# A pre-norm SSM, top-block feed-forward and attention model: half of the block selection moves into the feed-forward

**Trace summary.** How to read it: one execution, slowest core, us unless ns; L and a number is a source line. 1 busy time by engine, 2 the same in 40 slices (tenths; PEclk the granted TensorE clock), 3 DMA queues, 4 the chain that set the end, 5 groups by cost and what they waited for, 6 DMA issues and landing times. The chain is left out here.

```text
span 2124.1 us, 34964 instructions
## 1 busy us (share of the span) xinstructions
PE 2070.6 (97%) x13464; PEld 1689.6 (80%) x13468; DVE 1596.8 (75%) x1762; ACT 1455.8 (69%) x3148; POOL 783.1 (37%) x428
## 2 busy tenths in 40 slices
PE   8899999999999999999999999999799989999998
PEld 7788888888888888888888888887587758888876
DVE  6778788877877878887887787788623347878776
ACT  4777776777677778677777777773633358787872
POOL 2244444544354445444435444544344300101011
PEclk9999999999999999999999999999999999999999
DMA  3222222222132213222222221222042110101001
GB/s 106 110 90 72 98 104 76 80 100 80 70 109 81 96 74 110 71 79 100 80 88 91 93 86 70 104 85 52 30 135 90 51 44 21 31 21 31 13 3 40
DMA packets 56244, 157.51 MB, mean 74 GB/s; under 512 B 16656, under 2 KB 27152, under 8 KB 47632
## 3 DMA queue, kind: packets, MB, share of 16 engines
q1 hardware_dynamic: 56080, 155.28, 21.3%
HBM read 152.64 MB, written 2.62 MB: 73 GB/s over the span
## 5 line engine op out<-in xcount | busy, mean ns | idle before, releaser
L630 PE MATMUL PS<-xnh,wh 128*128 128x512 f32 x1272 | 509.5, 401 | 3.0 <-DVE arena L1699 1.8
L632 PE MATMUL PS<-xnh,wl 128*128 128x512 f32 x1272 | 497.3, 391 | 0.0
L631 PE MATMUL PS<-xnl,wh 128*128 128x512 f32 x1272 | 496.2, 390 | 0.0
L1693 DVE SCALAR_TENSOR_TENSOR arena<-PS,arena 128x1020 f32<-128x1020 f32 (+2 forms) x240 | 305.6, 1274 | 31.1 <-ACT arena L1270 25.4
L1231 ACT ACTIVATE PS<-x,arena 128x128 f32<-128x128 f32 x1024 | 307.8, 354 | 21.0 <-DVE arena L1725 20.0
L630 PEld LDWEIGHTS PS<-xnh,wh 128*128 128x128 f32 x1272 | 239.3, 188 | 57.6 <-issue 8.2
L451 POOL TENSOR_TENSOR zl<-arena,zh 128x1024 fp32r<-128x1024 f32 x63 | 176.8, 2807 | 293.7 <-ACT zh L1253 293.7
L632 PEld LDWEIGHTS PS<-xnh,wl 128*128 128x128 f32 x1272 | 239.1, 188 | 51.7
L631 PEld LDWEIGHTS PS<-xnl,wh 128*128 128x128 f32 x1272 | 239.6, 188 | 46.1
L447 POOL TENSOR_TENSOR arena<-arena 128x1024 f32<-128x1024 f32 x63 | 151.9, 2411 | 297.9 <-ACT arena L1249 297.9
L436 POOL TENSOR_TENSOR wl<-arena,wh 128x1024 fp32r<-128x1024 f32 x72 | 174.8, 2428 | 198.6 <-ACT wh L1220 198.6
(11 more groups left out here) (266 smaller groups left out, 4192.7 us busy)
## 6 DMA issues: line engine op xcount, KB each, us to landing
x<-decay SPq DMA_DIRECT2D x64, 1024.0 KB, 4.6
arena<-in_w_xg SPq DMA_DIRECT2D x72, 512.0 KB, 5.5
arena<-in_w_o SPq DMA_DIRECT2D x32, 512.0 KB, 3.5
arena<-in_w_f SPq DMA_DIRECT2D x28, 512.0 KB, 3.5
x<-in_x SPq DMA_DIRECT2D x3, 1024.0 KB, 6.8
arena<-in_w_h SPq DMA_DIRECT2D x16, 192.0 KB, 2.9
arena<-in_w_h SPq DMA_DIRECT2D x16, 129.0 KB, 2.8
out<-x SPq DMA_DIRECT2D x8, 256.0 KB, 2.1
```

Source lines behind the costliest of these rows:

```text
L630: mm(PS[:, bank], ah, bh, start=(n == 0), stop=False)
L631: mm(PS[:, bank], ah, bl, start=False, stop=False)
L632: last = mm(PS[:, bank], al, bh, start=False, stop=(n == len(terms) - 1))
L1693: ins = stt(o, pair_of(bank).rearrange("p q (b t) -> p q b t", t=SEQ)[:, :, :, :SEQ - k], w[:, 3 - k:4 - k], o, ALU.mult, ALU.add)
```

**Old kernel.**

| | before |
|---|---|
| time, median of 3 (range) | 2125.84 us (2125.33 to 2126.45) |
| profiled execution: its time, span | 2125.86 us, 2124.1 us |
| PE busy | 2070.6 us, 97% |
| DVE busy | 1596.8 us, 75% |
| ACT busy | 1455.8 us, 69% |
| POOL busy | 783.1 us, 37% |
| 1480 to 1500 us: PE, DVE, ACT busy; granted clock | 16.48, 17.27, 9.93 us; 0.91 |
| 1500 to 1520 us: the same | 13.03, 19.16, 19.72 us; 0.91 |
| 1560 to 1600 us: PE, DVE, ACT busy; granted clock | 40.00, 9.71, 13.62 us; 1.00 |
| 1700 to 1750 us: the same | 40.57, 24.75, 26.40 us; 0.93 |
| PE waits of over 1.9 us in 1700 to 1750 us | 1.93, 2.34, 2.44, 2.03 us |

**Task.**

```python
x = x + _L0_attn_ref(_layernorm(x), ...)      # state space, 128 heads of 64
x = x + _L0_ffn_ref(_layernorm(x), ...)
x = x + _L1_attn_ref(_layernorm(x), ...)      # latent attention
x = x + _L1_ffn_ref(_layernorm(x), ...)

def _L0_ffn_ref(x, c1_w, c2_w, w1, w2t):      # INTER = 1792, SPARSITY = 32, RANK = 16
    inter = xf @ c1_w.T @ c2_w.T
    blk = inter.reshape(B * T, 56, 32)
    idx = jnp.argmax(blk, axis=-1) + jnp.arange(0, INTER, SPARSITY)
    h = jax.nn.relu(jnp.einsum('bkm,bm->bk', w1[idx], xf))
    return jnp.einsum('bk,bkm->bm', h, w2t[idx])
```

**Change tried.** Only the first token half's eight selection steps stay ahead of the feed-forward. The second half's selection is cut into 28 pieces of 128 tokens by 256 inner columns. In the first ten feed-forward pairs three pieces run beside each pair: one between the hidden and the down product, one in the middle of the down product, one behind it. The rounded second factor of the scores moves into the output-weight buffers, since the feed-forward now uses the buffer where it stood. VectorE and ScalarE get the matching small steps, GpSimd computes the low part of the second token half in four portions, the first gate waits for seven masks instead of all, and the second sum is issued after the next gate. Loads for attention are issued at other points. In attention, three early queries go to banks of their own, one latent projection moves ahead of the first scores, and queries (0, 2) and (0, 3) move ahead of the transposes of their step. Some throw-away stretches change in length (24 to 40, 16 to 22, 12 to 14 or none).

Context lines of the diff are cut to one beside each changed line.

```diff
--- before.py
+++ after.py
@@ -31,6 +31,7 @@
 NF = 2 * FT1
+NPC = FT1 // 2 * NU // 2
 RANK = 16
@@ -165,7 +166,7 @@
         t1, t1h = zh[:, 0], zh[:, 1]
-        c2r = zl.rearrange("p k t -> p (k t)")[:, 0:F1]
+        c2r = [v.rearrange("p k t -> p (k t)")[:, 0:F1 // 2] for v in (woh, wol)]
         w_f = r(2, KD * P + D)
@@ -251,7 +252,8 @@
         def query_bank(i, j):
-            return C if i == 0 and j == 1 else A
...
+            return {(0, 1): C, (0, 3): Y0, (1, 1): Y1}.get((i, j), A)
@@ -271,6 +273,10 @@
             return v.rearrange("p k (q t) -> p k q t", t=2 * P)
...
+        def piece(j):
...
+            return j // 4, NU // 2 + j % 4
@@ -384,19 +390,23 @@
-            for n in range(NF):
-                if n >= 2:
-                    sp.wait_ge(s["fw2l"], n - 1)
-                sp.dma_start(w_f[:, n % 2], d["w_f"][n % FT1]).then_inc(s[f"w_f{n % 2}"], 16)
+            for m in range(NF):
+                if m >= 2:
+                    sp.wait_ge(s["fw2l"], m - 1)
+                sp.dma_start(w_f[:, m % 2], d["w_f"][m % FT1]).then_inc(s[f"w_f{m % 2}"], 16)
+                n = m
                 if n == 5:
-                    sp.wait_ge(s["mT"], 2 * NU)
+                    sp.wait_ge(s["c1_ps"], 2)
+                    sp.wait_ge(s["c2_r"], 3)
                     for dst, name in ((w_qc, "w_qc"), (w_kvc, "w_kvc"), (bq, "bq"), (bkv, "bkv"), (bv, "bv"), (bo, "bo"), (w_oT, "w_oT")):
                         sp.dma_start(dst, d[name]).then_inc(s["a_in"], 16)
+                if n == FT1 + 3:
+                    sp.wait_ge(s["mT"], NU + NPC)
                     for n in range(2):
...
                         sp.dma_start(bias_rows[n * NPAIR:(n + 1) * NPAIR], d["w_hB"][:, QB, n]).then_inc(s["a_in"], 16)
-                if n in (6, 7):
-                    heads_load(n - 6)
+                    for i in range(2):
+                        heads_load(i)
@@ -494,15 +504,19 @@
             po.wait_ge(s["c2_in"], 16 * 4)
-            nc.gpsimd.tensor_copy(c2r, c2).then_inc(s["c2_r"], 1)
+            for n in range(2):
+                last = nc.gpsimd.tensor_copy(c2r[n], c2[:, n * F1 // 2:(n + 1) * F1 // 2])
+            last.then_inc(s["c2_r"], 1)
             po.wait_ge(s["c2_r"], 1)
             R = slice(HP, P)
-            nc.gpsimd.tensor_tensor(c2r[R], c2[R], c2r[R].bitcast(F32), ALU.subtract).then_inc(s["c2_r"], 1)
...
-            for h in range(2):
-                po.wait_ge(s["ln_h"], h + 3)
-                nc.gpsimd.tensor_tensor(xnl[:, :, half(h)], xn[:, :, half(h)], xnh[:, :, half(h)].bitcast(F32), ALU.subtract)\
-                    .then_inc(s["ln_l"], 1)
+            for n in range(2):
+                nc.gpsimd.tensor_tensor(c2r[n][R], c2[R, n * F1 // 2:(n + 1) * F1 // 2], c2r[n][R].bitcast(F32), ALU.subtract)\
+                    .then_inc(s["c2_r"], 1)
+            po.wait_ge(s["c2_r"], 3)
...
+            po.wait_ge(s["ln_h"], 3)
+            nc.gpsimd.tensor_tensor(xnl[:, :, half(0)], xn[:, :, half(0)], xnh[:, :, half(0)].bitcast(F32), ALU.subtract)\
+                .then_inc(s["ln_l"], 1)
@@ -513,6 +527,12 @@
                 rest(n, 1, "fw2h", "fw2l")
+                if 4 <= n < 4 + KD:
+                    po.wait_ge(s["ln_h"], 4)
+                    k = n - 4
+                    last = nc.gpsimd.tensor_tensor(xnl[:, k, half(1)], xn[:, k, half(1)], xnh[:, k, half(1)].bitcast(F32), ALU.subtract)
+                    if k == KD - 1:
+                        last.then_inc(s["ln_l"], 1)
@@ -607,13 +627,13 @@
                     mean_wide(n, 0, sd)
-                busy(16, S)
+                busy(22, S)
                 mean_wide(n, 1, sd)
...
                 busy(30, B)
-                for h in range(2):
-                    spread(n, h)
-                    busy(12, C + h)
+                spread(n, 0)
+                busy(14, C)
+                spread(n, 1)
                 for h in range(2):
@@ -624,21 +644,22 @@
-            def split(bank, terms):
...
+            def split(bank, terms, pause=None):
                 for n, (ah, al, bh, bl) in enumerate(terms):
+                    if pause and n == len(terms) - 1:
+                        pause()
                     mm(PS[:, bank], ah, bh, start=(n == 0), stop=False)
...
-            def weigh_in(bank, k, part, h):
+            def weigh_in(bank, k, part, h, pause=None):
                 return split(bank, [(wh[:, k, col(part * KD + kk)], wl[:, k, col(part * KD + kk)],
-                                     xnh[:, kk, half(h)], xnl[:, kk, half(h)]) for kk in range(KD)])
+                                     xnh[:, kk, half(h)], xnl[:, kk, half(h)]) for kk in range(KD)], pause)
...
             pe.wait_ge(s["dt_set"], 1)
-            busy(24, A)
+            busy(40, A)
             layernorm(0, ([("x_in0", 16)], [("x_in1", 16)]), sd=sd)
@@ -814,10 +835,10 @@
                 if v in (0, NU):
-                    pe.wait_ge(s["c2_r"], 2)
+                    pe.wait_ge(s["c2_r"], 3)
                     pe.wait_ge(s["t1"], 2 + v // NU)
-                for n in range(2 * q, 2 * q + 2):
-                    last = mm(PS[:, n, 0:QF], t1[:, col(u)], c2r[:, n * QF:(n + 1) * QF], start=True, stop=True)
+                for n in range(2):
+                    last = mm(PS[:, 2 * q + n, 0:QF], t1[:, col(u)], c2r[q][:, n * QF:(n + 1) * QF], start=True, stop=True)
                 last.then_inc(s["in_ps"], 1)
@@ -879,43 +900,71 @@
-            def hidden(n):
+            def hidden(n, pause=None):
                 pe.wait_ge(s["fw1l"], n + 1)
...
                     pe.wait_ge(s["hs"], n - 1)
-                weigh_in(A + n % 2, n % 2, 0, n // FT1).then_inc(s["h_ps"], 1)
...
-            def down(n):
+                weigh_in(A + n % 2, n % 2, 0, n // FT1, pause).then_inc(s["h_ps"], 1)
...
+            def down(n, pause=None):
                 k, at = n % 2, n % FT1
...
                 for m in range(KD):
+                    if pause and m == KD // 2:
+                        pause()
                     for e, (w, v) in enumerate(((wh, zh), (wh, zl), (wl, zh))):
...
-            for v in range(2 * NU):
-                if v == 2 * NU - 1:
-                    pe.wait_ge(s["ln_l"], 4)
+            def step(j):
...
+                if j == 0:
+                    pe.wait_ge(s["eqT"], NU)
+                    pe.wait_ge(s["t1"], 3)
+                if j < NPC:
+                    f, u = piece(j)
+                    pe.wait_ge(s["eq"], NU + j)
+                    for n in range(2):
+                        q, at = divmod(2 * f + n, FT1 // 2)
+                        last = mm(PS[:, T, col(n)], t1[:, col(u)], c2r[q][:, col(at)], start=True, stop=True)
+                    last.then_inc(s["in_ps"], 1)
+                if 2 <= j < NPC + 2:
+                    pe.wait_ge(s["eqT"], NU + j - 1)
+                    pe.wait_ge(s["mT"], NU + j - 2)
+                    mm(PS[:, S, SEQ:], ahead, eqT[:, j % 2, 0:2], start=True, stop=True).then_inc(s["first_ps"], 1)
+                if 1 <= j < NPC + 1:
+                    pe.wait_ge(s["eq"], NU + j)
+                    pe.wait_ge(s["eqT"], NU + j - 1)
+                    for n in range(2):
+                        last = nc.tensor.transpose(PS[:, S].bitcast(BF16)[:, col(n)], eq[:, (j - 1) % 2, col(n)], identB[:, :])
+                    last.then_inc(s["eqT_ps"], 1)
...
+            for v in range(NU):
+                if v == NU - 1:
+                    pe.wait_ge(s["ln_l"], 3)
                     hidden(0)
                 turn_part(v)
-                if v + 2 < 2 * NU:
+                if v + 2 < NU:
                     in_part(v + 2)
...
                     first_part(v - 1)
-            hidden(1)
-            first_part(2 * NU - 1)
+            hidden(1, lambda: first_part(NU - 1))
...
             for n in range(NF):
+                if n + 1 == FT1:
+                    pe.wait_ge(s["ln_l"], 4)
                 if 0 < n < NF - 1:
                     hidden(n + 1)
+                if 3 * n < NPC + 2:
+                    step(3 * n)
                 if n == 0:
-                    pe.wait_ge(s["mT"], 2 * NU)
+                    pe.wait_ge(s["mT"], NU)
                 if n == FT1 + 1:
@@ -934,7 +983,11 @@
                     widen_pair(1, sdn[:, col(2)]).then_inc(s["ln_rw"], 1)
-                down(n)
+                if 3 * n < NPC + 2:
+                    down(n, lambda: step(3 * n + 1))
+                    step(3 * n + 2)
+                else:
+                    down(n)
@@ -981,7 +1034,11 @@
                 pe.wait_ge(s["cb_l"], 2 * i + 2)
-                if i or j > 1:
+                if i == 0 and j == 2:
+                    pe.wait_ge(s["ql"], 1)
+                elif i == 1 and j == 0:
+                    pe.wait_ge(s["ql"], 3)
+                elif query_bank(i, j) == A and j + i:
                     pe.wait_ge(s["ql"], 4 * i + j)
@@ -1076,14 +1133,12 @@
             query(0, 1)
+            pe.wait_ge(s["ln_xn"], 6)
+            latent_A(1, Y0)
```

(96 more changed lines are left out.)

**Predicted.** VectorE was taken to pace selection and TensorE the feed-forward. Terms -17.0 + 16.2 - 1.5 - 4.5 - 1.0 = -7.8, softened to -7, gave 2118.8 us, range 2111 to 2128.

**Outcome.** The edit saved 1.0% of the run time.

The kernel after takes 2104.19 us, median of 4 (2103.34 to 2106.11), against 2126.14 us before: ratio 0.9898, 95% interval 0.9881 to 0.9915. That is 22 us faster, three times the forecast of 7 us and outside its range.

The account below looks back on a forecast made before the run.

Parts of the forecast that it names:

- the term for the start of attention: Start of attention: separate banks and the earlier latent product remove about half of four waits near 2 us, -4.5 us.
- The price of the pieces: Feed-forward: each of 28 pieces adds five narrow matmuls, 0.58 us per piece including the reload of wide weights, +16.2 us.
- longer fillers: Extra throw-away stretches only fill waits, 0 us.
- The eight steps: Selection ahead of the feed-forward: eight of sixteen steps go, each 2.12 us and paced by VectorE, -17.0 us.
- a quicker clock in this stretch: Selection: fewer short stalls mean less time at the lower of TensorE's two clocks, -1 us.
- The first gate: Start of the feed-forward: the first gate no longer waits for the last mask, -1.5 us.
- The way to a slower kernel that the forecast named: Feed-forward pieces: TensorE waits another 0.5 us per piece, adding 14 us, kernel at 2133 us; chance of slower 0.15.
- What came back: Some waits reappear elsewhere in the kernel, so the sum of -7.8 us was softened to -7.

**Why the prediction was wrong.**

The forecast was 7 us faster, with a range down to 15 us faster; it came out 22 us faster. The direction and most mechanisms held. The step that failed is the term for the start of attention: the forecast expected half of four waits of about 2 us to go, -4.5 us, and put the lower clock behind them at nothing; nearly all the waiting went and the lower clock with it, -11.9 us. Of the 13.1 us by which the profiled executions differ from the summed terms of the forecast (-20.9 against -7.8), this term is 7.4. The price of the pieces is 2.7, longer fillers 2.3, a wait that the forecast left out 1.7.

**The main cause.** The gain has two large parts. Halving the selection ahead of the feed-forward and hiding the rest in it is worth 8.1 us (19.9 us shorter to the first down product, 11.8 us longer behind it). The reordered start of attention is worth 11.9 us. Run apart against the kernel before, the attention parts alone gave 11.6 us (ratio 0.9941, 0.9922 to 0.9960), and everything but them 7.5 us (0.9966, 0.9953 to 0.9979). Their sum, 19.1 us, falls short of 22 by less than these intervals allow.

**The eight steps, forecast -17.0 us: held.** From first maximum to last comparison VectorE took 18.10 us for eight steps and 35.73 for sixteen, -17.6. The forecast booked 1 us more for a quicker clock in this stretch. It doesn't show: 17.6 us and the 2.2 us of the first gate are the whole 19.9 us of this stretch. The granted clock is 0.94 over the shorter stretch and was 0.93 over the longer one, and VectorE, which sets the pace here, takes 1.08 and 1.09 us for its two instructions of a step in both.

**The first gate, forecast -1.5 us: -2.2, by another path.** The forecast had VectorE's first gate wait for the last mask before and no longer after. In the kernel before the gate waited for the hidden product, 3.26 us, and for no mask; after, it waits longer, 5.04 us, for the seventh mask. What shortens the way is that ScalarE now copies the gated values before it writes the last mask: VectorE's wait for that copy was 4.72 us and is 0.70. That the number came out near is luck.

**The pieces, forecast +16.2 us: +13.5.** The forecast priced five narrow matmuls at 0.58 us together, from a row of fp32 matmuls of 128 columns that start 0.14 us apart. Measured were 0.48 us: 11.8 us more in the stretch plus 1.7 us of a wait that went, over 28. By the starts, two fp32 score products take 0.18 us, the bf16 product with the triangular matrix 0.12, two bf16 transposes 0.08, the way back to wide products 0.09. The narrow matmuls of both types were overpriced: at 0.14 us each the two fp32 ones alone would be 0.27. With every narrow matmul of a piece issued twice the kernel took 2115.8 us and the stretch 11.6 us more, 0.41 us a piece, with TensorE busy for all of its 107.2 us; with single pieces it is busy for all of the 95.6 us. So no trip to another engine is hidden in the price. The way to a slower kernel that the forecast named, a further 0.5 us of waiting per piece, didn't occur at all.

**The wait at the change of halves, not in the forecast: -1.7 us.** The diff moves VectorE's sum of the first half, which takes 2.3 us, behind the gate of the next block, and TensorE's wait of 1.70 us there is gone. The forecast saw 4.0 us ahead of the down products and counted 1.5 of them, all at the first gate.

**The start of attention, forecast -4.5 us: -11.9.** The forecast saw waits of 1.93, 2.34, 2.44 and 2.03 us and guessed that half would go. Of 9.4 us of waiting 8.0 went. It priced waits as waits only: the lower clock was counted once, 1 us, for the selection, though the granted clock of 0.93 in this part of the trace stood in the table. The same 155 matmuls took 32.4 us before and 28.5 after. That is 3.9 us of lower clock, which came after two of the waits. The miss of 7.4 us is thus 3.5 us of waits and 3.9 us of clock.

**What the three attention parts do together.** Separate banks alone shortened this stretch by 2.1 us, the earlier latent projection alone by 1.0, the earlier queries alone by 1.8: 4.9 us in sum, and 11.9 together. By the measured times the gap is smaller: 3.0, 2.7 and 3.3 us, 9.0 in sum, against 11.6, and each of the three is uncertain by 2 us, the 11.6 by 4, so the times alone don't show that the parts need each other. The waits nearly add up, 3.2 + 2.3 + 1.4 = 6.9 of 8.0 us. The clock is the open part. The busy time of the same matmuls was 31.7 to 33.8 us in all six profiled kernels that keep a wait of 2.3 us or more, with a part at 1.2 GHz in each, and 28.5 us at a granted clock of 1.00 in all four that have none. Which removal lowers it by how much can't be read: with the start of attention left as it was and everything else changed it was 1.4 us longer than before, as much as with the banks alone (1.1) or the projection alone (1.3). The mean clock of the whole program over all executions points the same way: 0.9949 before, 0.9941 with the banks, 0.9951 with the projection, 0.9958 with the order, 0.9968 with all three. One thousandth is an estimated 2 us of a busy TensorE (0.001 of 2,120 us), so all three are worth about 4 us of clock and the single ones about 1 us in sum; single executions of one kernel differ by 0.001 and more.

Not every wait is followed by the lower clock: of the four of before two were (0.69 and 0.60 over 4 us), and the same wait of 1.93 us wasn't when the rest of the kernel had changed (1.00 over 4 us). The Trainium skill, "TensorE: Matmul & The Clock Gate", section "HAM oscillation", describes waits for DMA between short bursts of work that bring the clock down again and again. The trace agrees in part: the waits here are for other engines, mostly VectorE, the clock fell behind some of them, and without them it stayed at 1.00 throughout. Which wait is the decisive one wasn't separated: banks and order without the projection weren't tried.

**The fillers, forecast 0.** The start was 2.3 us shorter in the profiled execution. 0.3 us of it is an earlier input; the rest lies behind the start of the first layer norm's second sum, which took 1.08 instead of 1.94 us. With the short fillers put back the kernel took 2105.5 us (ratio 0.9906) against 2104.2 (ratio 0.9898), and the intervals overlap. One kernel with short fillers, whose input came about 1 us earlier, had the quick start as well. So 1 to 2 us are likely, and not shown.

**What came back, softened by 0.8 us in the forecast: 1.3 us.** It lies in three other stretches, 0.36, 0.36 and 0.62 us; their cause is open.

**What to carry to other kernels.**

Where TensorE shows several waits of about 2 us with short work between them, price them with the lower clock behind them: take the busy time of the same matmuls in an undisturbed stretch, and book the gain of the clock only for the case that all the waits go. Judge single removals by several executions: in one profile each removal here looked like 1 to 2 us, by the measured times like 3, and the clock alone moved by over 1 us without a change. A serial stage paced by VectorE can be cut up and spread over a stage that TensorE fills: it then costs only the issue time of its narrow matmuls, here 0.48 us for five. When a stage ends, look at which of ScalarE's last jobs the next stage needs first.

**What was unexpected of the hardware.**

The same code behind the same waits doesn't run at the same clock in every kernel: with the start of attention unchanged its matmuls took 32.4 us in one kernel and 33.8 in another (granted clock 0.92 and 0.88 over the stretch), and a wait of 1.93 us was followed by 0.69 in one and by 1.00 in the other. At the start of the program the records show a granted clock of 1.00 while 24 filler matmuls of 128 columns took 2.72 us, 0.113 each, and 20 of them took 1.29 us, 0.06 each, later on (1465 us in the kernel before): so at the start the durations are about those of 1.2 GHz, though the record says 2.4.
